# A transformer block on one core: the slots of Gelu and layer norm in another order, and the shifted copy of the values in column blocks

## The diff under test

The values' shifted copy is issued in every slot for one column block instead of every fourth slot for four. In layer norm the last product with the row factor moves from VectorE to GpSimd and the gain is applied by ScalarE with the shift, one slot later. ScalarE's parts of layer norm move ahead of its copy of the values, except the square of the root. The gates are one slot later, the three Gelus become one instruction in the slot after the last gate, in the middle of ScalarE's slot, with both table loads written out. The up projection uses `qk_psum` alone, two chunks at step 9 and one at step 10, and the down projection is at step 11. The closing has 17 slots instead of 16. The diff, without the weight loads that move by one slot:

```diff
 raw = xn[:, 0:4, :].rearrange("p (k q) t -> p k q t", k=2)
-sq = xn[:, 4:6, :]
+sq = ln_std[:, :, :]
 rnb = norms[:, 0:4 * S].rearrange("p (k q t) -> p k q t", k=2, q=2)
...
 f_sq, f_xn = (ln_sq[:, i, :] for i in range(2))
-gel = (xn[:, 6, :], xn[:, 7, :], ln_std[:, 0, :])
+gel = xn[:, 4:7, :]
 tables_n = swapped[:, 0, :, :].rearrange("p q t -> p (q t)").rearrange("p (j f d) -> p j f d", j=T, f=4)
...
 U = B * PAIRS
-SWAP_IN, RNB_IN, VB_IN, SCALE_IN, LN_IN, FFN_IN = 2 * 16, 4 * 16, 2 * 16, 16 * 16, 2 * 16, 2 * 16
+SWAP_IN, RNB_IN, VB_IN, SCALE_IN, LN_IN, FFN_IN = 2 * 16, 4 * 16, 7 * 16, 16 * 16, 2 * 16, 2 * 16
 FFN_AT = 13
...
 HEAD, BODY, END, AFTER = Span(0, 2 * U), Span(-U, 2 * U), Span(-U, U), Span(-U, 0)
-AFTER_SLOTS = 16
+AFTER_SLOTS = 17
 def stream(engine, slot):
...
         def shift_values(l, g):
-            hf = g // 4 % 2
+            hf, j = g // 4 % 2, g % 4
             sp.wait_ge(v_read, l * U + g + 1)
-            sp.dma_start(v_sh[32:128, hf, :, :, :], v_in[0:96, hf, :, :, :]).then_inc(vb_in[hf], 16)
-            sp.dma_start(v_sh[0:32, hf, 1:T, :, :], v_in[96:128, hf, 0:T - 1, :, :]).then_inc(vb_in[hf], 16)
+            sp.dma_start(v_sh[32:128, hf, j, :, :], v_in[0:96, hf, j, :, :]).then_inc(vb_in[hf], 16)
+            if j + 1 < T:
+                sp.dma_start(v_sh[0:32, hf, j + 1, :, :], v_in[96:128, hf, j, :, :]).then_inc(vb_in[hf], 16)
...
                 shift_residual(l, b)
-            if s % 4 == 3 and span.live(s):
+            if span.live(s):
                 shift_values(l, s)
...
                     load_out_weights(l, s // 4)
...
                     since(sp, ffn_done, l * B)
...
+        def normalise_rows(f):
+            pool.wait_ge(fr_ready, f + 1)
+            pool.wait_ge(fsq_ready, f + 1)
+            alone(pool)
+            pool.tensor_tensor(f_c, f_c, f_v, ALU.mult).then_inc(fn_ready, 1)
+
         low_part(0, 0)
...
                 add_parts(l, s)
+            b = span.batch(s, 3)
+            if b is not None:
+                normalise_rows(l * B + b)
             if s < 5 and span.live(0):
...
         def root_of_variance(f):
             act.wait_ge(fv_ready, f + 1)
-            act.activation(f_sq, f_v, ACT.Ln).then_inc(flog_ready, 1)
+            act.activation(f_sq, f_v, ACT.Ln, scale=4.0).then_inc(flog_ready, 1)
             act.wait_ge(flog_ready, f + 1)
             act.activation(f_root, f_sq, ACT.Exp, scale=-0.5).then_inc(froot_ready, 1)
+
+        def square_of_root(f):
             act.wait_ge(froot_ready, f + 1)
-            act.activation(f_sq, f_root, ACT.Square).then_inc(frsq_ready, 1)
-
-        def shift_scale(l, b):
+            act.activation(f_sq, f_root, ACT.Square, scale=2.0).then_inc(frsq_ready, 1)
+
+        def scale_shift(l, b):
             f = l * B + b
...
             alone(act)
-            act.activation(f_xn, f_c, ACT.Identity, bias=vec[:, 1:2], scale=-0.5).then_inc(xn_ready, 1)
+            act.activation(f_xn, f_c, ACT.Identity, bias=vec[:, 1:2], scale=vec[:, 0:1]).then_inc(xn_ready, 1)
         def keep_gate(l, b, c):
...
                 alone(act)
-            act.activation(halves(gel[c])[0:m, :, :], spare[0:m, :, :], ACT.Identity,
+            act.activation(halves(gel[:, c, :])[0:m, :, :], spare[0:m, :, :], ACT.Identity,
                            bias=vec[0:m, 6 + c:7 + c]).then_inc(gate_read, 1)
...
         def gates(f):
             act.wait_ge(gate_read, f * 3 + 3)
-            for c in range(3):
-                m = FC[c]
-                act.activation(gel[c][0:m, :], gel[c][0:m, :], ACT.Gelu).then_inc(gel_ready, 1)
-            act.preload_act_table_set("natural_log_exp_and_others")
+            act.activation(flat(gel), flat(gel), ACT.Gelu).then_inc(gel_ready, 1)
...
         def slot(l, s, span):
+            burst = span.batch(s, 8)
             if span.live(s - 3):
...
             for c in range(3):
-                b = span.batch(s, 4 + c)
+                b = span.batch(s, 5 + c)
                 if b is not None:
...
                 copy_pt(l, s - 3)
+            if burst is not None:
+                act.preload_act_table_set("gelu_and_others")
+                if span.live(s - 4):
+                    copy_ot(l, s - 4)
+                gates(l * B + burst)
+                act.preload_act_table_set("natural_log_exp_and_others")
             if span.live(s):
...
                 root_of(l, s, 1)
-            if span.live(s - 4):
+            if span.live(s - 4) and burst is None:
                 copy_ot(l, s - 4)
...
                 high_part(l, s // PAIRS + 1)
-            if span.live(s + 1):
-                copy_values(l, s + 1)
             b = span.batch(s, 1)
...
                 root_of_variance(l * B + b)
-            b = span.batch(s, 3)
+            b = span.batch(s, 4)
             if b is not None:
-                shift_scale(l, b)
-            b = span.batch(s, 6)
+                scale_shift(l, b)
+            if span.live(s + 1):
+                copy_values(l, s + 1)
+            b = span.batch(s, 2)
             if b is not None:
-                gates(l * B + b)
+                square_of_root(l * B + b)
...
             since(pe, own_ready, l * U + n)
-            for step, sem_of, count in ((8, hid_ready, 2), (9, hid_ready, 3), (10, ffn_done, 1)):
+            for step, sem_of, count in ((9, hid_ready, 2), (10, hid_ready, 3), (11, ffn_done, 1)):
                 fb = span.batch(n - 1, step)
...
                     f = l * B + fb
-                    pe.wait_ge(sem_of, f + 1 if step == 10 else f * 3 + count)
+                    pe.wait_ge(sem_of, f + 1 if step == 11 else f * 3 + count)
             if n < PAIRS and hp % 2 == 0:
...
         def scores(l, n, span):
             pe.wait_ge(qk_ready, l * U + n + 1)
-            for step, sem_of in ((1, fc_ready), (2, fv_ready), (8, hid_ready)):
+            for step, sem_of in ((1, fc_ready), (2, fv_ready)):
                 fb = span.batch(n + 2, step)
                 if fb is not None:
-                    f = l * B + fb
-                    pe.wait_ge(sem_of, f * 3 + 1 if step == 8 else f + 1)
+                    pe.wait_ge(sem_of, l * B + fb + 1)
             for c in range(3):
-                fb = span.batch(n + 2, 4 + c)
+                fb = span.batch(n + 2, 5 + c)
                 if fb is not None:
...
                 pe.wait_ge(fx_in, (f + 1) * LN_IN)
-                since(pe, hid_ready, f * 3 - 2)
+                since(pe, gate_read, f * 3)
             else:
...
-        def first_up(l, b, s, span):
-            pe.wait_ge(gate_read, (l * B + b) * 3 + 3)
-            pe.wait_ge(sub_ready, span.count(l, s - 3))
+        def up(l, b, chunks, s, span):
+            f = l * B + b
+            pe.wait_ge(own_ready, span.count(l, s))
+            since(pe, hid_ready if chunks[0] else ffn_done, f * 3 + 2 if chunks[0] else f)
             alone(pe)
-            for h in range(2):
-                ins = nc.tensor.matmul(spare[:, h, :], w_1[:, 0:FC[0]], halves(f_xn)[:, h, :], start=True, stop=True)
-            ins.then_inc(up_done, 1)
-
-        def later_up(l, b, c, s, span):
-            pe.wait_ge(own_ready, span.count(l, s))
-            if c == 2:
-                pe.wait_ge(hid_ready, (l * B + b) * 3 + 2)
-            alone(pe)
-            nc.tensor.matmul(qk_psum[0:FC[c], 0, :], w_1[:, 128 * c:128 * c + FC[c]], f_xn,
-                             start=True, stop=True).then_inc(up_done, 1)
+            for c in chunks:
+                nc.tensor.matmul(qk_psum[0:FC[c], c % 2, :], w_1[:, 128 * c:128 * c + FC[c]], f_xn,
+                                 start=True, stop=True).then_inc(up_done, 1)
         def down(l, b, s, span):
...
             for c in range(3):
-                ins = nc.tensor.matmul(qk_psum[:, 0, :], w_2[0:FC[c], c, :], gel[c][0:FC[c], :],
+                ins = nc.tensor.matmul(qk_psum[:, 0, :], w_2[0:FC[c], c, :], gel[0:FC[c], c, :],
                                        start=c == 0, stop=c == 2)
...
             for c in range(3):
-                b = span.batch(s, 4 + c)
+                b = span.batch(s, 5 + c)
                 if b is not None:
                     gate_up(l, b, c, s, span)
-            b = span.batch(s, 8)
-            if b is not None:
-                first_up(l, b, s, span)
             if span.live(s - 4):
...
                 t_o(l, s - 4, span)
-            for c in range(1, 3):
-                b = span.batch(s, 7 + c)
-                if b is not None:
-                    later_up(l, b, c, s, span)
+            b = span.batch(s, 9)
+            if b is not None:
+                up(l, b, (0, 1), s, span)
             b = span.batch(s, 10)
+            if b is not None:
+                up(l, b, (2,), s, span)
+            b = span.batch(s, 11)
             if b is not None:
...
             alone(dve)
-            dve.tensor_tensor(halves(f_c), halves(f_x), spare, ALU.subtract).then_inc(fc_ready, 1)
```

(43 more changed lines are left out.)

## The program it belongs to

```python
def shift_tokens(t):
    a, s = jnp.split(t, 2, -1)
    s = jnp.pad(s, ((0, 0), (1, 0), (0, 0)))[:, :-1]
    return jnp.concatenate([a, s], -1)
...
    q = l2norm(q) * qs
    k = l2norm(k) * ksc
    # rotary embedding of q and k
    out = local_attention(q, k, v)   # own window and the one before
    return out @ Wo
...
def ffn_layer(x, g, bln, W1, b1, W2, b2):
    mu = x.mean(-1, keepdims=True)
    var = ((x - mu) ** 2).mean(-1, keepdims=True)
    xn = (x - mu) / jnp.sqrt(var + 1e-05) * g + bln
    hg = xn @ W1 + b1
    a, gate = jnp.split(hg, 2, -1)
    return a * jax.nn.gelu(gate, approximate=False) @ W2 + b2
...
for i in range(DEPTH):
    x = attn_layer(shift_tokens(x), Wqkv[i], q_scale[i], k_scale[i], Wo[i]) + x
    x = ffn_layer(shift_tokens(x), ln_g[i], ln_b[i], W1[i], b1[i], W2[i], b2[i]) + x
```

## Baseline

| | |
|---|---|
| time, median of 3 (range) | 4310.32 us (4291.52 to 4318.14) |
| profiled execution: time / span | 4311.79 us / 4310.0 us |
| TensorE busy (PE) | 3833.7 us, 89% |
| VectorE busy (DVE) | 2919.5 us, 68% |
| ScalarE busy (ACT) | 2893.3 us, 67% |
| GpSimd busy (POOL) | 2562.2 us, 59% |

### One profiled run, no edit

One profiled execution on the slowest core, in us unless ns is written; L12 is line 12 of the kernel. 1 busy time (PEld: TensorE's weight loads), 2 busy tenths in 40 slices (PEclk: granted clock), 3 DMA queues, 4 the chain that ended last, 5 costly groups with the idle time before them and its releaser, 6 DMA issues.

```text
span 4310.0 us, 166378 instructions
## 1 busy us (share of the span) xinstructions
PE 3833.7 (89%) x68960; PEld 2473.8 (57%) x68960; DVE 2919.5 (68%) x4180; ACT 2893.3 (67%) x4772; POOL 2562.2 (59%) x1898
## 2 busy tenths in 40 slices
PE   4889976999999999999999999899999999999997
PEld 1344424666666666666666666666666666666664
DVE  4666634776777767676776777676777767676774
ACT  3566644767677767767676777667677777777674
POOL 2222106766677666776666776666766667766662
PEclk6799957999999999999999999999999999999998
DMA  0000004555555555555555555555555555555553
GB/s 28 2 3 3 3 20 127 162 145 150 142 166 151 150 143 143 157 153 157 143 149 145 157 151 150 148 140 155 158 150 145 144 145 158 160 148 149 143 148 97
DMA packets 329819, 548.37 MB, mean 127 GB/s; under 512 B 50000, under 2 KB 260560, under 8 KB 319440
## 3 DMA queue, kind: packets, MB, share of 16 engines
q1 hardware_dynamic: 329040, 537.34, 44.1%
HBM read 21.50 MB, written 4.19 MB: 6 GB/s over the span
## 4 chain that ended last, share of the span: by engine, by line
PE 61%; ACT 9%; DVE 9%; issue 4%; DMA 0%; POOL 0%; SPq 0%; DVEq 0%; ACTq 0%; POOLq 0%
PE s_psum L1353 8%; PE ow_psum L1406 6%; PE ov_psum L1383 6%; PE ov_psum L1331 5%; PE t_psum L1394 5%; PE t_psum L1365 4%; PE s_psum L1435 3%; PE t_psum L1318 3%; PE qk_psum L1463 3%; PE qk_psum L1296 2%; PE qk_psum L1298 2%; PE qk_psum L1297 2%; PE qk_psum L1452 2%; PE s_psum L1348 2%; PE t_psum L1320 2%
## 5 line engine op out<-in xcount | busy, mean ns | idle before, releaser
L1092 POOL TENSOR_TENSOR swapped<-swapped,rope 128x512 f32<-128x512 f32 x768 | 1116.7, 1474 | 1098.0 <-DMA swapped<-xn 1094.9
L1181 ACT ACTIVATE v_in<-t_psum 128x512 f32<-128x512 f32 x384 | 230.1, 599 | 592.1 <-PE t_psum L1320 591.0
L1548 DVE SCALAR_TENSOR_TENSOR qk_t<-norms,z 128x1024 f32<-128x1024 f32 x384 | 604.1, 1573 | 23.3 <-DMA norms<-rnx 20.9
L1098 POOL TENSOR_TENSOR z<-z,swapped 128x512 f32<-128x512 f32 x384 | 601.9, 1568 | 0.0
L1555 DVE TENSOR_REDUCE mx<-s_psum 128x8 f32<-128x512 f32 x384 | 265.2, 691 | 443.7 <-PE s_psum L1353 443.3
L1533 DVE TENSOR_TENSOR z<-qk_psum,rope 128x1024 f32<-128x1024 f32 x384 | 467.3, 1217 | 139.4 <-ACT xn L1146 138.8
L1100 POOL TENSOR_TENSOR z<-z,swapped 128x512 f32<-128x512 f32 x384 | 544.7, 1419 | 0.0
L1406 PE MATMUL ow_psum<-oT,w_o 128*128 128x512 f32 x768 | 425.3, 637 | 0.8 <-ACT oT L1176 0.8
L1146 ACT ACTIVATE xn<-qk_psum 128x1024 f32<-128x1024 f32 x384 | 390.3, 1016 | 47.9 <-PE qk_psum L1298 45.7
L1383 PEld LDWEIGHTS ov_psum<-v_sh,pT 64*32 64x32 f32 x12288 | 324.0, 107 | 158.8 <-issue 158.8
L1353 PE MATMUL s_psum<-qk_t 64*32 64x64 f32 x24576 | 390.6, 220 | 27.2 <-issue 27.2
(11 more groups left out here) (161 smaller groups left out, 8303.0 us busy)
## 6 DMA issues: line engine op xcount, KB each, us to landing
swapped<-xn SPq DMA_DIRECT2D x768, 256.0 KB
norms<-rnx SPq DMA_DIRECT2D x1536, 128.0 KB
v_sh<-v_in SPq DMA_DIRECT2D x96, 780.0 KB, 5.8
v_sh<-v_in SPq DMA_DIRECT2D x96, 195.0 KB, 5.8
stage<-in_w_qkv SPq DMA_DIRECT2D x72, 128.0 KB, 2.6
ln_x<-xres SPq DMA_DIRECT2D x48, 128.0 KB
ln_x<-xres SPq DMA_DIRECT2D x48, 127.8 KB
w_o<-in_w_o SPq DMA_DIRECT2D x12, 256.0 KB, 3.7
```

The costliest lines, as they stand in the source:

```text
L1092: pool.tensor_tensor(x, x, rope[:, q, 1, :], ALU.mult).then_inc(other_ready, 1)
L1098: pool.tensor_tensor(z[:, k, 0, :], z[:, k, 0, :], swapped[:, k, 0, :], ALU.add).then_inc(z_ready, 1)
L1548: dve.scalar_tensor_tensor(qk_t[:, k, :, WIN:WIN + S], rnb[:, k, :, :], RN_CLAMP, z[:, k, :, :], ALU.max, ALU.mult).then_inc(qk_ready, 1)
```

## A guess before measuring

TensorE was taken to bound the six layers. Gains in the Gelu and layer norm slots summed to 48 x 3 us = 144 us, less 8 for a closing slot, giving about 4175 us, range 4080 to 4300.

## Measured

Faster: a run takes 4.2% less time than it did.

The kernel after takes 4127.47 us (median of 4 runs, 4125.08 to 4131.42); the kernel before, run beside it, 4314.23 us. The ratio is 0.9575, interval 0.9536 to 0.9614: 187 us less, 3.9 us for each of the 48 batches. The profiled execution has a span of 4122.2 us.

A forecast was written before the change was run, and what follows sets the result against it.

The forecast's parts named there:

- TensorE bounds: Six layers: TensorE's busy share is 99% in nearly every slice, so only stretches idle or at half clock can be won.
- The Gelu's move: Gelu slot: 4.2 us of table loads and Gelus move behind copy_pt, partly hidden; gain 1 to 1.5 us a batch.
- again a slow restart: Gelu slot after the change: TensorE would idle an estimated 2.4 us, then restart slowly again.
- The layer norm slot: VectorE's multiplications of 1.17 and 0.86 us precede the maximum while TensorE waits; three moves gain 1.3 to 2 us a batch.
- ScalarE's logarithm and exponential: Layer norm slot: they move ahead of the values' copy, into idle time; part of the 1.3 to 2 us a batch.
- The product on GpSimd: Layer norm slot: VectorE's 0.86 us multiplication goes to GpSimd; part of the 1.3 to 2 us a batch.
- The down projection's new slot: The down projection, needing no vector engine early, falls into the layer norm slot; part of the 1.3 to 2 us a batch.
- TensorE's wait of 28.8 us: Layer norm slot: TensorE waits 28.8 us in all for the result of VectorE's successive multiplications and maximum.
- The spread copy of the values: Shifted values: the same bytes spread over four slots; TensorE hardly waits for them, so nothing was counted.
- One more closing slot: End of the pipeline: one added closing slot costs about 8 us.
- The way to the other side: Late roots stall 6 us where 4 stood, extra transfers delay slots; near 4400 us. Slower by over 1%: chance 0.10.
- the sum of 144 us: Gelu and layer norm slots together: 48 x 3 us = 144 us gained, less 8, so about 4175 us.

## Looking back

### Why the prediction was right in sign and near in size, and which steps failed

The forecast was 4175 us (4080 to 4300), faster; the kernel took 4127.47 us against 4314.23 us. The main cause of the gain is the Gelu's move, 85 us of 187 us: with the table loads and the Gelu put back at the end of ScalarE's slot the kernel took 4212.9 us. It shortens TensorE's stop, and it spares most of the slow restarts behind it: the output projection behind the Gelu ran slow in 36 of 46 slots before, in 37 with the Gelu put back, and in 4 after. ScalarE's order in the layer norm (33 us, 4160.27 us with it and the product put back) and the spread copy of the values (37 us, 4164.76 us without it) follow. With all three put back the kernel took 4325.66 us, a ratio of 1.004 to the kernel before, so the rest of the change, taken together, gains nothing.

- **TensorE bounds, and only the stretches where it idles or runs at half clock can be won.** Held. In the six layers 95 us of idle time and 83 us of busy time went. Its wait for the exponentials fell from 147.6 us to 1.4 us. The busy share of 99% was misread: a 9 in the slices means 90% or more, and in the six layers TensorE was busy 92% of the time.
- **The Gelu's move gains 1 to 1.5 us a batch: a stop of 3 us and a slow restart before, an estimated 2.4 us of idle time and again a slow restart after.** Held in part. The first load ran beside TensorE's work, the attention product waited for the late roots, and the idle time left is 2.2 us a batch. The stop before was read too large: 147.6 us in 87 waits are not 3 us for each of 48 batches, since 27 us of them are waits of the layer norm slot; behind the Gelu stood 2.6 us a batch. What failed is "again a slow restart": the two output projection matmuls took over 1.3 us instead of 1.02 us in 36 of 46 slots before, and in 4 of 46 after. So 85 / 48 = 1.8 us came. With the Gelu back at the end of the slot the six layers took 99 us longer, 38 us of idle time and 61 us of busy time. The other work in the new slot helped too: with the Gelu at the slot's end, moving it from step 7 to step 8 alone took the kernel from 4212.9 to 4165.55 us, and the wait from 2.96 to 2.2 us, since the means of the next batch's layer norm (0.86 us) then stand ahead of the wait.
- **The layer norm slot gains 1.3 to 2 us a batch from three things.** One held, in part: ScalarE's logarithm and exponential in the time in which it waited for the values. Two failed. The product on GpSimd gains nothing: put back on VectorE the kernel took 4120.67 us, inside the interval of the kernel after. It is 0.79 us on VectorE there, and 1.39 us on GpSimd. The down projection's new slot is part of the rest, which together gains nothing. In all 33 / 48 = 0.7 us came. TensorE's wait of 28.8 us, which the prediction put down to VectorE's two multiplications, did fall to 1.7 us, but also in the kernel with the product back on VectorE. It stood at the first gate matmul, and the kernels without it share the gates one slot later; what that move alone is worth was not measured.
- **The spread copy of the values counts nothing, as TensorE hardly waits for them.** Failed: 37 us. No semaphore held TensorE; with four blocks at a time it stood in the middle of the score matmuls for 38.4 us in 33 stalls, and each of the 25 above 0.8 us ended 1.2 to 1.6 us after the transfer of a 16 KB block of instructions had ended. The kernel before has the same idle time at its score matmuls, 27.2 us put down to "issue", and the prediction did not ask what that was.
- **One more closing slot costs 8 us.** Failed: from the last maximum to the end are 54.5 us before and 55.3 us after. The closing slots hold little of the pipeline.
- **The way to the other side**, late roots that stall 6 us a batch where 4 stood, did not come: the next projection and the means covered the roots' delay but for 2.2 us, the wait at the head sums included.

So the sum of 144 us, 136 with the closing slot, came near 187 us in part by luck: a layer norm term two to three times too large stood against a Gelu term too small and a transfer term of nothing. The parts also overlap: one at a time they are worth 155 us, together 198 us.

### What to carry to other kernels

A fixed block of work on a side engine (here 4.0 us of table loads and Gelu) costs only what goes beyond the work that the bounding engine still has queued. So put it right behind the result that this engine needs soonest, into a slot in which it has other work queued ahead of the wait. Price TensorE's stop and the clock behind it apart, and count how often the slow restart comes over all slots: one slot picked from the trace can be the exception, as the one shown above is. Idle time of the bounding engine in the middle of a group without waits, marked "issue", is a term as well: compare its times with the instruction transfers and with the largest DMA of the slot. At the start of a group, look first at what the group waits for. When parts are undone one by one, undo them together too: here the sum of the single runs misses some 40 us.

### What the runs showed of the hardware

TensorE ran dry of instructions while a large copy was under way: 0.8 to 2.5 us a time in the 25 larger stalls, and none where the same bytes went in smaller parts, one slot at a time. How often it goes on at a lower granted clock after a stop went with the length of the stop: behind stops of 3.0 us on average the output projection was slow in 37 of 46 slots, behind 2.6 us in 36, behind 2.2 us in 20, and in 4 to 10 in the kernels that stop for some 1.4 us at the attention product and 0.6 to 0.8 us at the head sums. Stretches before, then after (columns: stretch, us, busy us of PE, PEld, DVE, ACT and POOL with instructions, PEclk, DMA share, GB/s); the last two lie behind the stops of two Gelu slots of the kernel after, the usual case and the rare one:

```profile
2030.90:2033.70 2.80, 2.80 (x32) 1.62 (x36) 2.03 (x3) 2.08 (x5) 2.80 (x3) 1.00 0.94 236
2040.00:2043.90 3.90, 2.67 (x10) 1.17 (x14) 1.22 (x1) 3.54 (x5) 3.53 (x3) 0.69 0.37 115
```

```profile
2035.00:2039.00 4.00, 4.00 (x93) 2.46 (x91) 3.97 (x5) 3.25 (x5) 3.73 (x3) 1.00 0.68 168
2052.40:2056.40 4.00, 3.07 (x87) 1.98 (x87) 3.97 (x5) 2.44 (x3) 4.00 (x3) 1.00 0.58 142
2122.50:2127.00 4.50, 4.50 (x86) 2.63 (x86) 3.89 (x5) 2.56 (x3) 4.50 (x4) 0.62 0.57 137
```

At 1.00 (2.4 GHz) the two output projection matmuls take 0.86 us, in the stretches at 0.69 and 0.62, which mix both levels, 1.71 us, the lower level of 1.2 GHz. A table load took 1.283 us on ScalarE, in each of the 112 of the kernel before. In 110 of them ScalarE's previous instruction had ended 0.02 us before, and in 107 its next one began 0.01 us behind. The Trainium skill's page ScalarE: Activation LUTs, section What ACT_TABLE_LOAD costs, has the same 1283 ns and adds a drain of about 1380 ns for each switch; the traces here show no such gap.
